# Scores, values and masks in four 64x64 tiles of TensorE's array, with a reordered step, in an eight-core attention and expert kernel

**Trace summary.** The page is one execution under the profiler, slowest core; times in us unless marked ns, Lnnn a source line. Parts: engine busy times, 40 slices in busy tenths (PEclk is TensorE's granted clock), DMA queues, the critical chain, the costliest instruction groups (busy, mean ns, idle before and its releaser), DMA issues.

```text
span 466.0 us, 7197 instructions; the slowest of 8 cores (462.1 to 466.0 us)
## 1 busy us (share of the span) xinstructions
PE 442.8 (95%) x2646; PEld 332.6 (71%) x2646; DVE 295.8 (63%) x630; ACT 214.7 (46%) x384; POOL 158.6 (34%) x211
## 2 busy tenths in 40 slices
PE   4799999999999999999989899999999999999996
PEld 4677777666688666787658578787788777677664
DVE  2558767877536797548888776766545344457862
ACT  1566454543644435754434323322425575544441
POOL 7263444447201443205746111100000115345541
PEclk9799999999998999999989999999999999999999
DMA  7843000600000019000000009000000000000020
GB/s 182 138 104 112 2 1 1 148 2 0 1 0 1 1 18 306 17 1 0 2 1 1 0 4 245 4 0 1 0 1 1 1 0 1 1 1 1 1 68 23
DMA packets 24790, 16.26 MB, mean 35 GB/s; under 512 B 10908, under 2 KB 23988, under 8 KB 24756
## 3 DMA queue, kind: packets, MB, share of 16 engines
q1 hardware_dynamic: 24756, 15.81, 13.9%
HBM read 14.74 MB, written 1.06 MB: 34 GB/s over the span
## 4 chain that ended last, share of the span: by engine, by line
PE 82%; DVE 7%; ACT 3%; issue 2%; DMA 2%; POOL 2%; SPq 1%; POOLq 0%; DVEq 0%; ACTq 0%
PE y_ps L753 14%; PE pair_ps L675 9%; PE scores_ps L709 9%; PE proj_ps L675 8%; PE pair_ps L735 8%; PE prT_ps L880 6%; PE scores_ps L880 5%; PE prT_ps L720 4%; PE pair_ps L909 4%; PE y_ps L909 3%; DVE y_sb L1610 2%; PE scores_ps L704 2%; DMA wo_late<-in_L_cond_wg 2%; PE proj_ps L576 2%; PE pair_ps L689 1%
## 5 line engine op out<-in xcount | busy, mean ns | idle before, releaser
L1377 POOL TENSOR_TENSOR sc<-sc,mx 128x520 f32<-128x520 f32 x48 | 52.4, 1093 | 126.1 <-DVE mx L1732 126.0
L709 PEld LDWEIGHTS scores_ps<-kBD,qT 128*64 128x64 f32 x768 | 42.4, 140 | 26.2 <-issue 26.2
L735 PE MATMUL pair_ps<-prT,vBD 128*128 128x512 f32 x96 | 52.1, 625 | 6.0 <-ACT oT L1099 3.1
L753 PE MATMUL y_ps<-wo_late,oT 128*128 128x256 f32 x240 | 55.2, 381 | 0.3 <-ACT oT L1099 0.3
L709 PE MATMUL scores_ps<-kBD,qT 128*64 128x128 f32 x768 | 54.3, 285 | 0.0
L1386 POOL TENSOR_TENSOR pr<-sc,rc 128x512 f32<-128x512 f32 x48 | 51.2, 1066 | 0.0
L753 PEld LDWEIGHTS y_ps<-wo_late,oT 128*128 128x128 f32 x240 | 44.4, 190 | 7.4 <-issue 1.4
L1742 DVE TENSOR_REDUCE den<-sc 128x8 f32<-128x520 f32 x48 | 32.9, 686 | 21.3 <-ACT sc L1112 21.0
L1394 POOL TENSOR_TENSOR rstd<-rs_in,minus_half 128x4 f32<-128x4 f32 (+2 forms) x16 | 15.2, 951 | 83.1 <-DVE rs_in L1489 82.8
L1117 ACT ACTIVATE prT<-prT_ps 128x512 f32<-128x512 f32 x48 | 27.9, 595 | 26.4 <-PE prT_ps L720 26.4
L1112 ACT ACTIVATE sc<-sc 128x520 f32<-128x520 f32 x48 | 30.1, 636 | 20.4 <-POOL sc L1377 20.3
(11 more groups left out here) (328 smaller groups left out, 947.5 us busy)
## 6 DMA issues: line engine op xcount, KB each, us to landing
wq_landing<-in_L_cond_Wq SPq DMA_DIRECT2D x3, 1024.0 KB, 7.1
X<-in_x SPq DMA_DIRECT2D x4, 256.0 KB, 6.8
wo_early<-in_L_cond_Wo SPq DMA_DIRECT2D x1, 1024.0 KB, 9.6
wo_late<-in_L_cond_Wout SPq DMA_DIRECT2D x1, 1024.0 KB, 7.4
wo_early<-in_L_cond_w_down SPq DMA_DIRECT2D x1, 1024.0 KB, 7.8
wq_landing<-in_L_cond_w_gate SPq DMA_DIRECT2D x2, 512.0 KB, 9.5
qT<-in_L_cond_w_up SPq DMA_DIRECT2D x2, 512.0 KB, 8.2
wo_late<-in_L_cond_Wo SPq DMA_DIRECT2D x1, 1024.0 KB, 6.2
```

Source lines behind the costliest of these rows:

```text
L709: last = nc.tensor.matmul(scores_ps[b * S:(b + 1) * S, 2 * n:2 * n + 2, :].rearrange("p h j -> p (h j)"), qT[:, par, n, t * P + b * S:t * ...
L735: nc.tensor.matmul(pv_ps, vBD[:, u % 2, t, b].rearrange("p h d -> p (h d)"), prT[:, :, b * S:(b + 1) * S], start=True, stop=True).then_inc ...
L753: last = nc.tensor.matmul(y_bank(tile), oT[:, tile % 2, n, :], w["wo"][:, n, :], start=(n == 0), stop=(n == NP - 1))
L1377: nc.gpsimd.tensor_tensor(sc[:, heads, :], sc[:, heads, :], mx[:, heads].unsqueeze(2).to_broadcast([P, HALF, S + 1]), ALU.subtract).then_i ...
```

**Old kernel.**

- Time, median of 3: 467.33 us (466.14 to 467.34)
- Profiled execution, its own time: 467.77 us, span 466.0 us on the slowest core
- VectorE, ScalarE, GpSimd busy: 295.8, 214.7, 158.6 us
- Score products, `L709`: 54.3 us busy, x768
- Value products, `L735`: 52.1 us busy, x96
- Mask products, `L704`, two masks: 12.2 and 6.4 us busy, x32 and x16
- Probability transposes, `L720`: 26.4 us busy, x192
- Sums of squared queries, `L689`: 7.7 and 7.7 us busy, x64 and x64

**Task.**

```python
q = (xn @ Wq).reshape(b, n, H, DH).transpose(0, 2, 1, 3) * scale
k, v = split(xn @ Wkv)                      # one head of 64 each, a null key and value put in front
sim = jnp.einsum('bhid,bjd->bhij', q, k) + bias
sim = jnp.where(causal_mask, neg, sim)
sim = jnp.where(mask_p[:, None, None, :], sim, neg)
attn = jax.nn.softmax(sim, axis=-1)
out = jnp.einsum('bhij,bjd->bhid', attn, v)
out = out.transpose(0, 2, 1, 3).reshape(b, n, INNER) @ Wo
x = x + layernorm(out, g_out)
```

**Patch.** Keys and values are no longer block diagonal: `kT` and `vv` hold them once in each half of the partitions. Score, mask and value products take 64 rows and write 64 output rows, each a quarter of the array. The heads in `scores_ps` are ordered by parity, swapped for the second sequence of a tile in the rows (`slot`), so bias, null bias, norms and sums of squares are laid out to match. The exponentials' tile has two buffers, `prT_ps` is one bank for both halves, `pv_ps` is two banks. A step of TensorE now does scores, output projection of the tile two before in quarters, transposes and values of the tile before. GpSimd splits the expert weights in other pieces, and the weight rows of the experts use all 128 rows.

```diff
+def slot(b, r):
+    return r ^ b
...
-        kBD = sb("kBD", [P, 2, TPG, SEQ, 2, S])
-        vBD = sb("vBD", [P, 2, TPG, SEQ, 2, DH])
+        kT = sb("kT", [P, 2, TPG, SEQ, S])
+        vv = sb("vv", [P, 2, TPG, SEQ, DH])
...
-            sc = attention("sc", [P, H, S + 1])
+            sc_both = attention("sc", [P, 2, H, S + 1])
...
-        prT_ps = ps("prT_ps", [P, NP, P])
-        pair_ps = ps("pair_ps", [P, 2, BANK])
-        pv_ps = pair_ps[:, 0, :].rearrange("p (c i) -> p c i", c=NP)
+        prT_ps = ps("prT_ps", [P, NP // 2, P])
+        pv_ps = ps("pv_ps", [P, SEQ, NP, S])
+        pair_ps = ps("pair_ps", [P, BANK])
...
                 for t in range(TPG):
                     at = t * HALF + 2 * n % HALF
-                    last = nc.tensor.matmul(qss_ps[half][:, at:at + 2], sq[:, n % 2, t * P:(t + 1) * P], pair_ones[:, :],
-                                            start=True, stop=True)
+                    for b in range(SEQ):
+                        last = nc.tensor.matmul(qss_ps[half][b * S:(b + 1) * S, at:at + 2],
+                                                sq[:, n % 2, t * P + b * S:t * P + (b + 1) * S], pair_ones[:, b, :],
+                                                start=True, stop=True)
...
-            def scores(u, t, half):
+            def scores(u, t):
...
-                nc.tensor.matmul(scores_ps[:, half * HALF:(half + 1) * HALF, :], seq_rows[:, :, :].rearrange("p b i -> p (b i)"),
-                                 mask_rows[mask_of[name]][:, g * TPG + t, :].unsqueeze(1).to_broadcast([P, HALF, S]),
-                                 start=True, stop=False, skip_group_check=True)
-                for n in range(half * NP // 2, (half + 1) * NP // 2):
-                    for b in range(SEQ):
+                tiles_of_array = [(s, b, slice(slot(b, s) * DH, slot(b, s) * DH + DH)) for s in range(2) for b in range(SEQ)]
+                for s, b, rows_of in tiles_of_array:
+                    nc.tensor.matmul(scores_ps[b * S:(b + 1) * S, s * NP:(s + 1) * NP, :], seq_rows[rows_of, b, :],
+                                     mask_rows[mask_of[name]][rows_of, g * TPG + t, :].unsqueeze(1).to_broadcast([DH, HALF, S]),
+                                     start=True, stop=False, skip_group_check=True)
+                for n in range(NP):
+                    for s, b, rows_of in tiles_of_array:
                         last = nc.tensor.matmul(
-                            scores_ps[b * S:(b + 1) * S, 2 * n:2 * n + 2, :].rearrange("p h j -> p (h j)"),
-                            qT[:, par, n, t * P + b * S:t * P + (b + 1) * S],
-                            kBD[:, par, t, b].rearrange("p h j -> p (h j)"), start=False, stop=True, skip_group_check=True)
+                            scores_ps[b * S:(b + 1) * S, s * NP + n, :],
+                            qT[rows_of, par, n, t * P + b * S:t * P + (b + 1) * S],
+                            kT[rows_of, par, t, b, :], start=False, stop=True, skip_group_check=True)
...
-                nc.tensor.matmul(pv_ps, vBD[:, u % 2, t, b].rearrange("p h d -> p (h d)"), prT[:, :, b * S:(b + 1) * S],
-                                 start=True, stop=True).then_inc(pv_done, 1)
+                for b in range(SEQ):
+                    for s in range(2):
+                        r = slot(b, s)
+                        last = nc.tensor.matmul(pv_ps[r * DH:(r + 1) * DH, b], vv[s * S:(s + 1) * S, u % 2, t, b, :],
+                                                prT[s * S:(s + 1) * S, :, b * S:(b + 1) * S], start=True, stop=True)
+                    last.then_inc(pv_done, 1)
```

More of the change, by code:

```diff
@@ L475, in load_bias @@
                 sp.dma_start(w["bnull"], rows(a[s["bnull"]], P, 0, 0, [[1, H]])).then_inc(n, 16)
-                for half in range(SEQ):
-                    sp.dma_start(w["bias"][half * S:half * S + S], a["fside_16xSxS_0"].rearrange("h i j -> i h j")
-                                 ).then_inc(n, 16)
+                for b in range(SEQ):
+                    for r in range(2):
+                        sp.dma_start(w["bias"][b * S:b * S + S, slot(b, r) * HALF:slot(b, r) * HALF + HALF],
+                                     a["fside_16xSxS_0"].rearrange("(n r) i j -> r i n j", r=2)[r]).then_inc(n, 16)
             def load_rest(name):
                 w, s, n = W[name], names[name], w_rest_landed[name]
-                if name == "L1":
-                    sp.dma_start(w["bnull"], rows(a[s["bnull"]], P, 0, 0, [[1, H]])).then_inc(n, 16)
                 for half in range(2):
@@ L522, in _ @@
             sp.wait_ge(rel_stored, 16)
-            for half in range(SEQ):
-                sp.dma_start(rel_rows[half * S:half * S + S],
-                             bass.AP(rel_dram.tensor, 0, [[1, S], [NPOS, H], [1, S]])).then_inc(rel_landed, 16)
+            for b in range(SEQ):
+                for r in range(2):
+                    sp.dma_start(rel_rows[b * S:b * S + S, slot(b, r) * HALF:slot(b, r) * HALF + HALF],
+                                 bass.AP(rel_dram.tensor, r * NPOS, [[1, S], [2 * NPOS, HALF], [1, S]])).then_inc(rel_landed, 16)
             load_rest("L1")
@@ L691, in query_sums @@
                 last.then_inc(sq_used, 1)
-            def scores(u, t, half):
+            def scores(u, t):
                 tile, par = u * TPG + t, u % 2
-                if t == 0 and half == 0:
+                if t == 0:
                     pe.wait_ge(proj_free[bank_of(u, "q", NP - 1)], nth_in_bank(u, "q", NP - 1) + 1)
                 if tile:
-                    pe.wait_ge(scores_used, 2 * (tile - 1) + half + 1)
-                if tile in (0, MOE_TILES) and half == 0:
+                    pe.wait_ge(scores_used, 2 * tile)
+                if tile in (0, MOE_TILES):
@@ L715, in probs_transposed @@
             def probs_transposed(tile, half):
[L716 to L720, removed]
+                if half == 0:
+                    pe.wait_ge(pr_ready, 2 * tile + 2)
+                if tile or half:
+                    pe.wait_ge(prT_ready, 2 * tile + half)
@@ L721, in probs_transposed, with values @@
+                for n in range(NP // 2):
+                    last = nc.tensor.transpose(prT_ps[:, n, :], pr[:, half * NP // 2 + n].rearrange("p s j -> p (s j)"),
                                                ident[:, :])
                 last.then_inc(prT_done, 1)
-            def values(tile, b):
+            def values(tile):
                 u, t = divmod(tile, TPG)
[L727 to L733, removed]
-                    pe.wait_ge(qss_read, 2 * ((tile + 1) // TPG - NG + 1))
-                nc.tensor.matmul(pv_ps, vBD[:, u % 2, t, b].rearrange("p h d -> p (h d)"), prT[:, :, b * S:(b + 1) * S],
-                                 start=True, stop=True).then_inc(pv_done, 1)
+                if t == 0:
+                    pe.wait_ge(v_ready, u + 1)
+                pe.wait_ge(prT_ready, 2 * tile + 2)
+                if tile:
+                    pe.wait_ge(oT_ready, 2 * tile)
+                if tile + 1 in (2 * TPG, 3 * TPG):
+                    pe.wait_ge(qss_read, 2 * ((tile + 1) // TPG - NG + 1))
+                for b in range(SEQ):
+                    for s in range(2):
[3 more added lines that the diff above has]
+                    last.then_inc(pv_done, 1)
@@ L767, in place @@
                         item(u + 1, kind, i)
[L769 to L773, removed]
+                if t == 0 and follows_late(u):
                     for n in range(NP - 2, NP):
                         query_sums(u, n)
-                if values_due:
-                    values(tile - 2, 1)
-                scores(u, t, 1)
+                scores(u, t)
+                place(0)
                 if tile in (3, 4):
@@ L790, in step @@
                         front(0, i)
[L791 to L800, removed]
+                if behind >= 2:
+                    for quarter in range(2):
+                        out_projection(tile - 2, quarter, 4)
                 if behind >= 1:
-                    for half in range(2):
-                        probs_transposed(tile - 1, half)
+                    probs_transposed(tile - 1, 0)
+                place(2)
+                if behind >= 2:
+                    out_projection(tile - 2, 2, 4)
                 place(3)
-                if behind >= 2:
-                    out_projection(tile - 2, 0)
-                place(4)
+                if behind >= 1:
+                    probs_transposed(tile - 1, 1)
                 if tile == FILL_TILE:
@@ L810, in step @@
                 if behind >= 2:
-                    out_projection(tile - 2, 1)
+                    out_projection(tile - 2, 3, 4)
                 if tile == 0:
                     pos_transposes(0)
-                place(5)
+                if t == TPG - 1 and late(u):
+                    for n in range(KC):
+                        item(u + 1, "xT", n)
+                place(4)
+                if behind >= 1:
+                    values(tile - 1)
```

(116 more changed lines are left out.)

175 lines of the change are left out of this document (95 added, 80 removed).

**Forecast.** TensorE was taken to bound the kernel. Savings of 48 us over 24 steps, less 8 for layer two, less 6 for unit ends and small waits, plus 2 from sums of squares, made 36 us: 432 us, range 418 to 456.

**Outcome.** The kernel now needs 2.6% less time.

| | before | changed |
|---|---|---|
| Median | 467.33 us | 455.06 us |
| Ratio to before, 95% interval | | 0.9736 (0.9707 to 0.9766) |
| Profiled execution, span of the slowest core | 466.0 us | 452.7 us |
| TensorE busy | 442.8 us | 395.0 us |
| TensorE idle (span less busy) | 23.2 us | 57.7 us |

What follows compares the result with a forecast made beforehand.

Steps and rivals of the forecast that it cites:

- 95% busy share: Whole kernel before the change: TensorE is busy for 95% of the span and so sets the time.
- four 64x64 tiles were expected to work at once: Scores, values and masks: four array tiles run together, as two already did; a tile's scores fall from about 2.06 to 1 us.
- the rest of the step, said to stay as it is: Layer three's step on TensorE: transposes and output projection keep their time; only the other 4.4 us shrink, to 2.4.
- The 0.3 us for turning the array from one tiling to the other: Each step on TensorE: about 0.3 us for switching the array between tilings, counted within the new 2.4 us.
- the 48 of the sum: All 24 steps on TensorE: 2 us saved in each, 48 us in total before deductions.
- the term for lost gain: Deductions from the 48 us: 8 us for layer two, some 6 us for unit ends and small ScalarE waits.
- 8 us off for layer two: Layer two's eight tiles: VectorE busy 6.42 of 7.00 us and ScalarE's order leave 8 us less gain.
- 6 us for unit ends and small waits: Unit ends, with the softmax chain exposed and no projection filling it, and small ScalarE waits elsewhere: some 6 us more.
- the full 2 us: Each step: scores, values and masks fall from 4.4 to 2.4 us on TensorE, saving 2 us.
- the sums of squared queries: The sums of squares: may give 2 us back, added to the gain.
- 1 us a step: Layer two's steps: about 1 us of the 2 us saving is kept in each.
- The way to a slower kernel that it named: Scores: weight loads do not overlap between tiles, sixty-four take 3.4 us a tile instead of 1.7; kernel near 475 us.

**Why the prediction was wrong.**

It forecast 432 us, 36 us of gain, and 12.3 us came, which is just inside its range of 418 to 456 us. The direction was right, the size was not. (36 us off 467.33 are 431 us, and the second value product takes 0.96 us and not the 0.86 that it read; neither matters here.) The stages named below are cut at the first mask product of each tile, on the slowest core of both kernels.

What bounds the kernel before: TensorE was said to, by its 95% busy share. Right: taking VectorE's maxima over 9 and not 65 columns, 0.23 and not 0.70 us apiece, 22 us in all, made the kernel before only 1.8 us faster.

What the array does: four 64x64 tiles were expected to work at once, since two already did. Right: all scores of a tile take 1.11 us, and 1.86 us when only two tiles alternate; a step of layer three without projections went from 8.88 to 7.01 us, 1.87 us less where 2 were forecast. In it scores, values and masks fell by 2.25 us, and the rest of the step, said to stay as it is, grew by 0.38, half of it a new wait for ScalarE. The 0.3 us for turning the array from one tiling to the other is in no run as a time of its own. TensorE's busy time fell by 47.8 us against the 48 of the sum, but that agreement is not clean: the same figure contains query sums that shrank by 5.5 us and projections that ran partly at the lower clock. The Trainium skill's page "TensorEngine Tiling (Array Packing)", section "Key Properties", says that tiles load weights and multiply in parallel. The trace agrees: 64 f32 records of 64 columns fit in 1.11 us, and their 64 weight loads in 1.19 us.

Where the gain does not come through: this is the step that failed, the term for lost gain. It took 8 us off for layer two, the only steps in which it counted VectorE as a second limit, and 6 us for unit ends and small waits, and gave layers one and three the full 2 us in every step. By stage, 36 us were forecast and 13.3 us are in the trace. Unit 0 was forecast at a gain of 8 us and measured at 0.1; unit 1's first three steps at 6 and 3.0; layer three's first seven steps at 14 and 7.6; the unit ends and the end of the kernel, with the sums of squared queries, at a gain of 2 and measured at a loss of 5.3; and 0.9 us went at the start. In layer three the seven steps gained -1.0, 0.5, 1.8, 1.5, 1.9, 1.9 and 1.1 us, so close to the full 2 us came in three of them.

Layer two's inner steps show 8.8 us where the forecast had 1 us a step, 6 us, but that is luck. Of the 8.8, 4.3 us belong to GpSimd's split of the expert weights, which the change moved out of unit 3 and which cost as much at its new place, and 1.5 us to a stretch at the lower clock that this core of the kernel before happened to have. About 3 us are left, half of the forecast.

The main cause of the measured outcome is this. Four tiles at once take some 48 us off TensorE, and about three quarters of it turn into idle time (23.2 us before, 57.7 after), because VectorE's work and the chain maxima, shift, exponentials, sums, reciprocals, probabilities become the longer path. Two runs show it from both sides. Giving TensorE 18 us of work back, by letting only two tiles alternate in the scores, cost 4.5 us. Taking 22 us off VectorE by the shorter maxima, with TensorE's work untouched, gave 10.6 us after the change and 1.8 us before it. In layer two the added TensorE work cost nothing, 25.61 against 25.62 us for three steps of unit 2 on the same core.

The second cause is the clock. From the first tile on, the slowest core of the changed kernel has six waits of 2 us and more, and at five of them the clock fell to 1.2 GHz, granted clock 0.50; on other cores the same wait of 2.33 us passed at full clock, so such a wait does not always bring it. At the lower clock the same eight records of the projection take 3.6 us and not 1.99. Filling the longest waits with products nobody reads brought the kernel to 453.19 us, and by the stages where it then stayed at full the clock is worth an estimated 5.8 us on the slowest core. The whole loss at the end of unit 1 is of this kind: 36.3 us before, 37.9 after, 36.3 with the waits filled. The prediction had no term for it.

Two causes named from the trace did not hold. Putting the old order of TensorE back at two unit ends cut a wait for the probabilities from 2.33 to 0.60 us and gave 456.39 us in all, since TensorE then waited 2.44 us for VectorE. Putting the split of the expert weights back into unit 3 shortened the start of the experts by 5.3 us and lengthened unit 3 by 4.3 us, 454.64 us. The first moved a wait from one product of VectorE to another; the second moved work of GpSimd that holds VectorE up wherever it runs beside it (2.66 us for an instruction with a median of 0.49).

The way to a slower kernel that it named, weight loads that do not overlap between tiles, did not occur: the 64 loads of a tile's scores take 1.19 us together.

How the rest divides among VectorE's work, the latency of the softmax chain and ScalarE's order stays open; the short maxima relieve the first two together, and layer three's seven steps gained only 0.7 us by them, so what holds its first steps stays open too.

**What to carry to other kernels.**

When an engine that is busy for 95% is relieved, look at what the second engine does in the same windows: in layer two both TensorE and VectorE were full before the change, and time taken from one alone could not come through. Charge the gain stage by stage, only where no other engine's chain is nearly as long, and treat the ends of units, where statistics of the next unit go ahead of the softmax, as bound by the chain. To learn what an engine's time is worth, add work to it alone and see how much arrives: here 4.5 of 18 us. And where one change moves several things, put each back alone before a stage's gain is credited to one of them.

**What the hardware showed.**

A VectorE comparison of two 128x256 tiles took 3.63 us while GpSimd subtracted, and the same kind of operation 0.43 us once GpSimd was done (timeline of the changed kernel at the start of the experts):

```profile
250.24 3.47 POOL L1424 TENSOR_TENSOR up_low<-qT,up_high 128x1536 fp32r<-128x1536 f32 x1
250.36 3.63 DVE L1837 TENSOR_TENSOR xn<-xn 128x256 f32<-128x256 f32 x1
...
256.55 0.43 DVE L1839 TENSOR_TENSOR xn<-xn 128x256 f32<-128x256 f32 x1
```

The Trainium skill's page "SBUF — State Buffer", section "Who interferes with whom", says that a VectorE instruction with two SBUF inputs contends with a GpSimd instruction that reads SBUF. The trace agrees: the comparison ends 0.28 us after the subtraction, and with the split moved away the same line took 0.42 us.

With the same products, their order alone set how many tiles of the array worked side by side: 64 records took 1.11 us when four tiles alternated and 1.86 us when two did, so going from two to four did not halve the time.
